# A two-layer transformer kernel: denominators in spare value columns, a stacked rank table, rank products and maxima by whole units

## The chip, the cores and the metric

The kernel runs on one core of a Trainium2 chip. Its time is the device time of one execution in microseconds (us). Five engines work beside each other, each through its own queue in order: TensorE (PE: matmuls into the PSUM memory), VectorE (DVE), ScalarE (ACT), GpSimd (POOL), and SyncE (SP), which here only starts transfers. They meet at semaphores. TensorE's clock has two levels, 1.2 and 2.4 GHz; the granted clock of a stretch is told as a share of 2.4 GHz.

## The reference

The input is x, 16 batches of 256 tokens of width 128. Each of two layers normalises x and adds an attention and a mixture of experts, both of the normalised x:

```
x = x + attn0(norm(x)) + experts0(norm(x))     # causal, 16 heads of 8; scores clipped to +-10; top-1 of 8 experts
x = x + attn1(norm(x)) + experts1(norm(x))     # 16 heads; 38 key offsets; gate; top-2 of 8 experts and a shared one
```

In the first layer's attention `softmax(clip(q.k) + mask) . v` is taken per head and projected by Wout. In the second a query sees only the keys at offsets 0 to 32, 48, 64, 96, 128 and 192 behind it; each offset has a bias per head, `alpha = softmax(q.k * scale + pos_bias)`, and the result is gated: `(alpha . v) * sigmoid(xn @ Wgate.T + bgate) @ Wout.T + bout`.

## The kernel before

**Layout.** Eight steps of two batches (512 tokens) per layer; step s holds batches n = 2s and 2s+1. The 16 heads are 8 pairs; the two heads of a pair lie on partitions 0 to 63 and 64 to 127. A batch's scores are computed transposed (keys on partitions in blocks of 64, queries along the columns, causal parts only) in five units i = 0 to 4 of 1024 columns (two PSUM banks): units 0 to 3 hold two pairs each, w = 0 and 1, with key blocks 0, 1 and 3; unit 4 holds block 2 of all pairs. q and k are split in three bf16 parts stacked over 48 contraction rows, so a score product (L1512) has 48 or 51 rows and 64 columns, and the two heads of a pair run in two quarters of the array.

**First layer.** Scores alternate between `psS[0]` and `psS[1]`; ScalarE takes the exponential (L1261), VectorE clips (`clip`, L677), and TensorE forms the weighted sums (`weigh`, L1549) in three parts k: k = 0 follows units 0 and 1, k = 1 units 2 and 3, k = 2 unit 4. A weighted sum has the values (`vals`, 128 rows of keys by 32 columns) as the stationary operand and the probabilities as the moving one, in f32. There is one group of 32 partitions of `psN` for two pairs: pair 2g fills its first 16 rows (two heads of 8), pair 2g+1 the other 16, each with zeros in the other's columns of `vals`. Columns 0 to 255 of `psN` get the sums. The same moving columns then go through the array again with `ones_pad` as the stationary operand, which puts each head's denominator on each of its 8 rows, in columns 256 to 511. `finish` (L679) takes the reciprocal of the denominators and multiplies; `out_project` (L1554) applies Wout, `add_out` (L695) adds the result to `X`.

**Second layer.** The softmax needs the largest score of a row ahead, and gets it by ranking: `rank(m, i)` (L1721) forms batch m's scores the other way round (queries on partitions, keys along the columns) in `psS[0]`, again in five units, and adds a table of position biases, `query_parts`, as two bf16 parts k by an identity product (L1748, L1751: `ident16`, 128 rows by 128 columns, against the high part and then the low part). The table differs between the even and odd head of a pair, so it stands on partitions 0 to 63 for the one and 64 to 127 for the other. A unit is worked in two halves w, one PSUM bank each; a half waits for the maximum of the same bank of the unit before. `maxima` (L932) reduces each half (L936) from 512 columns to 8; `negate` (L939) joins them, and `turn_maxima` (L1755), ScalarE and a transfer put the negated maxima, in three bf16 parts, under q as rows 48 to 50. `score1` (L1710) then forms the real scores in `psS[1]`, the only buffer for them; `add_bias` (L914) adds the key table (L922, L928) and frees it; ScalarE takes the exponential in place. The gate is `eg = exp(-(xn @ Wgate + bgate))` (`gate_out`, L1348), and `finish` divides by `(1 + eg) * denominator`.

**Order.** Each engine's order is written out by hand. `body1` of TensorE (L1813) goes, for the first batch of a step: rank 0 of the batch ahead, weigh 1 and the waits for the former batch, `turn` of normalised tokens, rank 1, gate, score 0, weigh 2, rank 2, projection (q, k) of two steps ahead, score 1, rank 3, score 2, rank 4, values, score 3, out projection of the former batch, weigh 0, turn of the maxima, score 4; the second batch the same without gate, projection and values. VectorE (L1050): maxima 0 and 1, bias 0, maxima 2, bias 1, split of q and k, finish of the former batch, maxima 3, streaming and moments of a coming step (first five of the batches at least), bias 2, maxima 4, negate, addition, bias 3, normalisation, bias 4. Ahead of the first step all five units of batch 0 are ranked (L1809).

**Table and routing.** `load_table` (L328) loads the biases of the keys and of the queries mirrored, 2048 columns of f32 on 128 partitions each; in step 1 of the first layer POOL turns and splits them in four passes (`split_tables`, L500). In step 2 VectorE chooses the first layer's experts (`choose0`, `weights0`, `slots0`, L780 to L810) between its clips; POOL then scatters the 32 tiles of normalised tokens (`scatter0`, L512, one indirect transfer each) and loads the experts' tokens (`load_expert`), which TensorE needs at the start of step 5 (`turn_expert`). POOL also casts parts of q and k for every step (`low`, L483).

Of the kernel before, what the change touches and what calls it, by code (L numbers as in the profile page):

```python
# [15 lines left out]
ALU = mybir.AluOpType  # L16
# [48 lines left out]
def build(nc, x, wqkv0, wout0, wg0, w_exp0, b_exp0, wqkv1, bqkv1, wout1, bout1, wgate1, bgate1, pos_bias,  # L65
# [9 lines left out]
    with ctx:  # L75
# [10 lines left out]
        ident16 = sb("ident16", [P, P], BF16)  # L86
        cap = sb("cap", [P, 2 * T])
# [17 lines left out]
        query_parts = tables[:, TW:2 * TW].bitcast(BF16).rearrange("p (k a c) -> p k a c", k=2, a=PAIRS)  # L105
# [71 lines left out]
        ones_pad = sb("ones_pad", [P, 2, VW])  # L177
# [3 lines left out]
        rden = sb("rden", [P, T])  # L181
# [16 lines left out]
        scored, exp_done, clipped, weighed = sem("scored"), sem("exp_done"), sem("clipped"), sem("weighed")  # L198
        rden_done, heads_done, out_ps, x_done = sem("rden_done"), sem("heads_done"), sem("out_ps"), sem("x_done")
# [11 lines left out]
        neg_step, gated, lined, bias_added = sem("neg_step"), sem("gated"), sem("lined"), sem("bias_added")  # L211
# [55 lines left out]
        def _(sp):  # L267
# [60 lines left out]
            def load_table(to, a, done):  # L328

                for h2 in range(2):  # L330
                    sp.dma_start(to[BLK * h2:BLK * (h2 + 1)],
# [117 lines left out]
        def _(pool):  # L449
# [27 lines left out]
            for u in range(VB):  # L477
                last = pool.memset(vals[u][:], 0.0)
# [21 lines left out]
            def split_tables():  # L500
# [3 lines left out]
                pool.wait_ge(query_table_in, 32)  # L504
                pool.wait_ge(table_step, 1)
                pool.tensor_copy(query_parts[:, 0], backward(turned_query)).then_inc(table_step, 1)
                pool.wait_ge(table_step, 2)
                pool.tensor_tensor(turned_query, turned_query, backward(query_parts[:, 0]), ALU.subtract).then_inc(table_step, 1)
                pool.wait_ge(table_step, 3)
                pool.tensor_copy(query_parts[:, 1], backward(turned_query)).then_inc(table_step, 1)  # L510
# [38 lines left out]
            def body(s, first, last):  # L549
# [7 lines left out]
                if s == 1:  # L557
                    split_tables()
# [65 lines left out]
        def _(dve):  # L624
# [54 lines left out]
            def finish(u, n):  # L679

                dve.wait_ge(weighed, 3 * n + 3)
# [1302 lines left out]
```

## Time and profile before

| | us |
|---|---|
| median of 3 runs | 1048.02 (1043.74 to 1049.31) |
| profiled execution | 1051.18 |
| its span, first to last instruction | 1049.4 |
| TensorE busy | 824.4 (79%), 10,514 matmul records |
| VectorE busy | 596.1 (57%), 1,360 |
| ScalarE busy | 355.5 (34%), 589 |
| GpSimd busy | 308.5 (29%), 315 |
| mean granted TensorE clock | 0.862 |

The profiled execution is one run of its own and need not be the median. An f32 matmul stands in the trace as two records, a bf16 one as one. Busy times of an engine are unions over its overlapping instructions, so four matmuls in four column groups count once. Times in the rows are us from the span's start unless marked ns.

### The profile page before, as it was taken

What the parts mean: (1) busy time and instruction counts of PE and PEld (TensorE: products, weight loads), DVE (VectorE), ACT (ScalarE), POOL (GpSimd) and SP (SyncE); (2) the same over time, 40 slices, a digit from 0 to 9 for tenths busy, and PEclk for the clock granted to TensorE, in tenths of its full rate; (3) what the DMA queues carried; (4) which work ended last, traced back from release to release, by engine and by line L of the source; (5) the groups of instructions that cost most, each with busy time, mean ns of one, the idle gap of its engine ahead of it and who ended that gap; (6) DMA issues with size and microseconds to landing.
All of it is one profiled execution on the core that took longest, in us unless ns stands there. A gap on an engine that the chain in (4) does not pass through costs nothing.

```text
span 1049.4 us, 26009 instructions
## 1 busy us (share of the span) xinstructions
PE 824.4 (79%) x10514; PEld 602.2 (57%) x10514; DVE 596.1 (57%) x1360; ACT 355.5 (34%) x589; POOL 308.5 (29%) x315
## 2 busy tenths in 40 slices
PE   3575978738874788888988888989868999999980
PEld 1354856526642465555755555666647888887650
DVE  3488588817662677777657777777642222221432
ACT  3553244514532133243222322232233333333320
POOL 5235017833164131301010102777000000002775
PEclk8588698969985788898978888888879999999995
DMA  6967455657118424424230606241013666663222
GB/s 184 200 152 175 101 111 117 144 115 182 54 42 179 84 72 86 121 54 131 48 76 3 122 3 109 73 115 56 7 48 101 199 189 188 195 193 102 73 81 72
DMA packets 101794, 114.21 MB, mean 109 GB/s; under 512 B 12019, under 2 KB 88288, under 8 KB 98528
## 3 DMA queue, kind: packets, MB, share of 16 engines
q1 hardware_dynamic: 94272, 96.01, 38.4%
q0 software_dynamic: 7424, 16.79, 5.5%
q8 instruction: 74, 1.21, 0.5%
q14 instruction: 24, 0.20, 0.1%
HBM read 71.43 MB, written 46.18 MB: 112 GB/s over the span
## 4 chain that ended last, share of the span: by engine, by line
PE 46%; DVE 18%; POOL 13%; issue 10%; DMA 6%; ACT 4%; SPq 4%; DVEq 0%; POOLq 0%; ACTq 0%
PE psN L1549 10%; POOL tables L619 6%; PE psS L1512 5%; PE psS L1748 5%; PE psN L1933 4%; PE psS L1742 4%; DMA tables<-in_L_ffn_w 4%; POOL x_slots L519 3%; DVE wide_all L928 3%; DVE rden L687 3%; PE psA L1482 2%; PE psS L1923 2%; ACT XN L1210 2%; DVE granules L936 2%; PE psA L1461 2%
## 5 line engine op out<-in xcount | busy, mean ns | idle before, releaser
L1366 ACT ACTIVATE wide_all<-wide_all 128x1024 f32<-128x1024 f32 x80 | 84.5, 1057 | 230.4 <-DVE wide_all L928 211.2
L1549 PE MATMUL psN<-wide_all,vals 128*32 128x192 f32 (+3 forms) x2048 | 134.3, 337 | 12.9 <-DVE wide_all L677 4.9
L936 DVE TENSOR_REDUCE granules<-psS 128x8 f32<-128x512 f32 x160 | 106.2, 685 | 62.9 <-PE psS L1748 60.5
L677 DVE SCALAR_TENSOR_TENSOR wide_all<-wide_all,cap 128x1024 f32<-128x1024 f32 x80 | 101.0, 1278 | 63.9 <-ACT wide_all L1261 62.1
L1512 PE MATMUL psS<-qs,ks 48*64 48x256 bf16 (+7 forms) x2048 | 111.0, 249 | 30.2 <-DVE wide_all L928 19.0
L619 POOL DMA_INDIRECT tables<-y_slots,slots_at x64 | 61.2, 956 | 247.5 <-DMA y_slots<-tables 228.3
L1512 PEld LDWEIGHTS psS<-qs,ks 48*64 48x64 bf16 (+1 forms) x2048 | 89.9, 114 | 68.5 <-issue 27.9
L1549 PE MATMUL psN<-wide_all,ones_pad 128*32 128x192 f32 (+3 forms) x2048 | 125.3, 327 | 0.0
L1742 PE MATMUL psS<-ks,qs 48*64 48x128 bf16 (+3 forms) x1024 | 68.8, 247 | 43.4 <-DVE granules L936 36.8
L1261 ACT ACTIVATE wide_all<-psS 128x1024 f32<-128x1024 f32 x80 | 81.2, 1024 | 63.1 <-PE psS L1512 62.9
L1431 ACT ACTIVATE wide_all<-psS,tables 128x256 f32<-128x256 f32 x160 | 62.9, 475 | 105.2 <-PE psS L1923 56.2
L928 DVE TENSOR_TENSOR wide_all<-psS,tables 128x512 f32<-128x512 f32 (+2 forms) x192 | 86.2, 504 | 19.4 <-PE psS L1512 19.4
L486 POOL CAST q_parts<-q_rest 128x512 bf16<-128x512 f32 x16 | 9.9, 622 | 279.3 <-DVE q_rest L663 213.2
L1549 PEld LDWEIGHTS psN<-wide_all,vals 128*32 128x32 f32 x2048 | 60.2, 118 | 43.3 <-issue 12.1
L1748 PE MATMUL psS<-tables,ident 128*128 128x256 bf16 (+2 forms) x768 | 82.0, 245 | 1.9 <-issue 1.9
L1742 PEld LDWEIGHTS psS<-ks,qs 48*64 48x64 bf16 x1024 | 42.5, 111 | 68.3 <-DVE granules L936 41.9
L1549 PEld LDWEIGHTS psN<-wide_all,ones_pad 128*32 128x32 f32 x2048 | 65.6, 121 | 25.1 <-issue 10.6
L1933 PE MATMUL psN<-tables,wide_all 128*128 128x128 f32 x640 | 79.4, 277 | 0.0
L1923 PE MATMUL psS<-tables 128*128 128x256 f32 x320 | 75.6, 380 | 0.9 <-DVE tables L1121 0.9
L1933 PEld LDWEIGHTS psN<-tables,wide_all 128*128 128x128 f32 x640 | 74.5, 192 | 1.3
L596 POOL DMA_INDIRECT x_slots<-XN,slots_at x64 | 61.7, 965 | 19.4 <-issue 19.4
L1748 PEld LDWEIGHTS psS<-tables,ident 128*128 128x128 bf16 x768 | 55.4, 100 | 18.2 <-issue 3.3
(245 smaller groups left out, 1167.3 us busy)
## 6 DMA issues: line engine op xcount, KB each, us to landing
tables<-in_L_ffn_w SPq DMA_DIRECT2D x80, 256.0 KB, 3.0
qs<-scr_q SPq DMA_DIRECT2D x32, 384.0 KB, 6.4
ks<-scr_k SPq DMA_DIRECT2D x32, 384.0 KB, 9.7
scr_q<-q_parts SPq DMA_DIRECT2D x32, 192.0 KB
scr_k<-k_parts SPq DMA_DIRECT2D x32, 192.0 KB
tables<-x_slots SPq DMA_DIRECT2D x40, 128.0 KB, 2.2
y_slots<-tables SPq DMA_DIRECT2D x40, 128.0 KB, 2.9
scr_q<-q_parts SPq DMA_DIRECT2D x32, 128.0 KB
```

What stands on the lines that cost most here:

```text
L619: pool.indirect_dma_start(picked[:, t, k, :], None, y_slots, bass.IndirectOffsetOnAxis(ap=slots_at[:, k, t:t + 1], axis=0))\
L677: dve.scalar_tensor_tensor(out=to, in0=to, scalar=CLIP_LO, in1=top, op0=ALU.max, op1=ALU.min).then_inc(clipped, 1)
L928: last = dve.tensor_tensor(to[:, :, at:at + width], psS[1][:, :, at:at + width], key_table[:, p0:p0 + 3:2, 0:width], ALU.add)
L936: dve.tensor_reduce(out=granules[:, 16 * i + 8 * w:16 * i + 8 * (w + 1)], in_=psS[0][:, w, :].rearrange("p (g c) -> p g c", c=BLK), axis=A ...
L1261: act.activation(probs[i].rearrange("p (a c) -> p a c", a=2), psS[(UNITS * n + i) % 2][:], ACT.Exp, scale=SCALE).then_inc(exp_done, 1)
L1366: act.activation(probs[i], probs[i], ACT.Exp).then_inc(exp_done, 1)
L1512: last = pe.matmul(ps[r:r + BLK, w, at:at + width], kb[r:r + rows, p, t0 + BLK * b:t0 + BLK * (b + 1)], qb[r:r + rows, p, t0 + BLK * b:t0 ...
L1549: last = pe.matmul(psN[u][VW * g:VW * (g + 1), to:to + width], stationary, probs[i][:, from_:from_ + width], start=(k == 0 and b == 0 and ...
L1742: pe.matmul(psS[0][r:r + BLK, w, at:at + width], qb[r:r + HROWS, p, t0 + BLK * b:t0 + BLK * (b + 1)], kb[r:r + HROWS, p, t0:t0 + width], s ...
L1748: last = pe.matmul(psS[0][:, w, at:at + width], ident16[:], query_parts[:, k, p, T - width:T], start=False, stop=True, skip_group_check=True)
L1923: pe.matmul(psS[u][:, c // 2, c % 2 * SLOTS:(c % 2 + 1) * SLOTS], block_bufs["w1", u][:, c * P:(c + 1) * P], block_bufs["xT", u], start=Tr ...
L1933: last = pe.matmul(psN[u][:, t * D:(t + 1) * D], wide[u][:, c * SLOTS + t * P:c * SLOTS + (t + 1) * P], block_bufs["w2", u][:, c * D:(c + ...
```

## The change

Three edits, and what they need.

1. **Denominators.** Every pair gets its own columns of `psN` (pair 2g+a the columns a*256 on), its 16 values stand in columns 0 to 15 of its 32 value columns, and columns 16 and 17 hold ones for the keys of the first and of the second head. The products with `ones_pad` go. `finish` transposes 32x32 blocks of all 512 columns out of PSUM, so that a head's denominator stands beside its values, takes the reciprocal of 32 numbers a partition, multiplies in two operations and transposes back. The buffer `psN` is free after the first transpose (`heads_turned`). The gate becomes `tanh(x/2) + 1` times the heads, with 0.5 in Wout.
2. **Rank table.** `query_parts[:, h2]` holds for head h2 of the pairs the high part on partitions 0 to 63 and the low part on 64 to 127, so one product of 128 rows by 64 columns (`two_ident`, two identities of 64 stacked) adds both parts; there is one for each head. The table of the second head is loaded and split in step 2 of the first layer: three more passes on POOL, two more transfers.
3. **Whole units.** `rank` forms a unit over both banks (score products of both halves, then the identity products) and waits for the whole maximum of the unit before; `maxima` reduces 1024 columns at once.

```diff
-        query_parts = tables[:, TW:2 * TW].bitcast(BF16).rearrange("p (k a c) -> p k a c", k=2, a=PAIRS)
+        query_parts = tables[:, TW:2 * TW].bitcast(BF16).rearrange("p (h a c) -> p h a c", h=2, a=PAIRS)
...
+        heads_T = sb("heads_T", [P, 2, T // 32, 32])
+        rden = sb("rden", [P, T // 32, 2, 2])
+        divided = sb("divided", [P, T // 32, 2, 2, DK])
+        ungated = heads_T[:, 0].rearrange("p q r -> p (q r)")
...
-                    load_table(turned_key, 0, key_table_in)
-                    load_table(turned_query, 1, query_table_in)
+                    load_table(turned_key, 0, (0, 1), key_table_in)
+                    load_table(turned_query, 1, (0, 0), query_table_in)
...
+                if s == 1:
+                    sp.wait_ge(table_step, 4)
+                    load_table(turned_query, 1, (1, 1), query_table_in)
...
             for u in range(VB):
-                last = pool.memset(vals[u][:], 0.0)
+                pool.memset(vals[u][:, :, :, 0:2 * DK], 0.0)
+                pool.memset(vals[u][:, :, :, 2 * DK + 2:VW], 0.0)
...
+            def split_query_table(h2):
+
+                pool.wait_ge(query_table_in, 32 * (h2 + 1))
+                pool.wait_ge(table_step, 3 * h2 + 1)
+                pool.tensor_copy(query_parts[:, h2], backward(turned_query)).then_inc(table_step, 1)
+                pool.wait_ge(table_step, 3 * h2 + 2)
+                pool.tensor_tensor(turned_query, turned_query, backward(query_parts[:, h2]), ALU.subtract).then_inc(table_step, 1)
+                pool.wait_ge(table_step, 3 * h2 + 3)
+                pool.tensor_copy(query_parts[BLK:P, h2], backward(turned_query[BLK:P])).then_inc(table_step, 1)
+                pool.wait_ge(table_step, 3 * h2 + 4)
...
                 if s == 1:
-                    split_tables()
+                    split_key_table()
+                    split_query_table(0)
+                if s == 2:
+                    split_query_table(1)
...
             def finish(u, n):
 
                 dve.wait_ge(weighed, 3 * n + 3)
+                dve.transpose(heads_T[:].rearrange("p a q r -> p (a q r)"), psN[u][:]).then_inc(heads_turned, 1)
+                dve.wait_ge(heads_turned, n + 1)
+                dve.reciprocal(rden[:], heads_T[:, :, :, 2 * DK:2 * DK + 2].rearrange("p a q h -> p q a h")).then_inc(rden_done, 1)
+                dve.wait_ge(rden_done, n + 1)
+                for a in range(2):
+                    dve.tensor_tensor(divided[:, :, a], heads_T[:, a, :, 0:2 * DK].rearrange("p q (h d) -> p q h d", d=DK),
+                                      bass.AP(tensor=rden[:].tensor, offset=rden[:, :, a, :].offset,
+                                              ap=[[T // 8, P], [4, T // 32], [1, 2], [0, DK]]), ALU.mult).then_inc(divided_done, 1)
+                dve.wait_ge(divided_done, 2 * n + 2)
+                turned = divided[:].rearrange("p q a h d -> p (q a h d)")
                 if layer[0]:
+                    dve.transpose(ungated, turned).then_inc(ungated_done, 1)
+                    dve.wait_ge(ungated_done, n + 1 - B)
                     dve.wait_ge(eg_out, n // 2 - NS + 1)
-                    dve.scalar_tensor_tensor(out=rden[:], in0=eg[n // 2 % 3][:, u * T:(u + 1) * T], scalar=1.0,
-                                             in1=psN[u][:, T:2 * T], op0=ALU.add, op1=ALU.mult).then_inc(gated, 1)
-                    dve.wait_ge(gated, n - B + 1)
-                    dve.reciprocal(rden[:], rden[:]).then_inc(rden_done, 1)
+                    dve.wait_ge(out_ps, n)
+                    dve.scalar_tensor_tensor(out=heads[:], in0=eg[n // 2 % 3][:, u * T:(u + 1) * T], scalar=1.0, in1=ungated,
+                                             op0=ALU.add, op1=ALU.mult).then_inc(heads_done, 1)
                 else:
-                    dve.reciprocal(rden[:], psN[u][:, T:2 * T]).then_inc(rden_done, 1)
-                dve.wait_ge(rden_done, n + 1)
-                if n:
-                    dve.wait_ge(out_ps, n)
-                dve.tensor_tensor(heads[:], psN[u][:, 0:T], rden[:], ALU.mult).then_inc(heads_done, 1)
+                    if n:
+                        dve.wait_ge(out_ps, n)
+                    dve.transpose(heads[:], turned).then_inc(heads_done, 1)
...
-                for w in range(2):
-                    dve.wait_ge(ranked, 2 * (UNITS * m + i) + w + 1)
-                    dve.tensor_reduce(out=granules[:, 16 * i + 8 * w:16 * i + 8 * (w + 1)],
-                                      in_=psS[0][:, w, :].rearrange("p (g c) -> p g c", c=BLK), axis=AX.X, op=ALU.max).then_inc(maxed, 1)
+                dve.wait_ge(ranked, UNITS * m + i + 1)
+                dve.tensor_reduce(out=granules[:, 16 * i:16 * (i + 1)], in_=psS[0][:].rearrange("p a (g c) -> p (a g) c", c=BLK),
+                                  axis=AX.X, op=ALU.max).then_inc(maxed, 1)
...
-                act.activation(eg[step % 3][:], psA[:], ACT.Exp, scale=-1.0, bias=bqkg[:, 2:3]).then_inc(eg_out, 1)
+                act.activation(eg[step % 3][:], psA[:], ACT.Tanh, scale=0.5, bias=bqkg[:, 2:3]).then_inc(eg_out, 1)
...
                 for b, at, group in cells:
                     width = T - BLK * b
-                    for part in range(2):
-                        to = part * T + BLK * b
-                        for g, (p, i, w) in enumerate(group):
-                            from_ = w * 2 * T + (p // 2 * P if at is None else at)
-                            stationary = vals[n % VB][:, b, p, :] if part == 0 else ones_pad[:, p % 2, :]
-                            last = pe.matmul(psN[u][VW * g:VW * (g + 1), to:to + width], stationary, probs[i][:, from_:from_ + width],
...
+                    to = a * T + BLK * b
+                    for g, (p, i, w) in enumerate(group):
+                        from_ = w * 2 * T + (p // 2 * P if at is None else at)
+                        last = pe.matmul(psN[u][VW * g:VW * (g + 1), to:to + width], vals[n % VB][:, b, p, :],
+                                         probs[i][:, from_:from_ + width], start=(k == 0 and b == 0), stop=(k == 2),
+                                         skip_group_check=True)
...
+                if m or i:
+                    pe.wait_ge(maxed, UNITS * m + i)
+                if i < 4:
+                    cells = [(w, pair_of(i, w), b, at) for b, at in RANK_BLOCKS for w in range(2)]
+                else:
+                    cells = [(p % 2, p, 1, p // 2 * P) for p in range(PAIRS)]
+                for c, (w, p, b, at) in enumerate(cells):
+                    width = BLK * (b + 1)
+                    for h2 in range(2):
+                        r = BLK * h2
+                        pe.matmul(psS[0][r:r + BLK, w, at:at + width], qb[r:r + HROWS, p, t0 + BLK * b:t0 + BLK * (b + 1)],
+                                  kb[r:r + HROWS, p, t0:t0 + width], start=(c < 2), stop=True, skip_group_check=True)
+                if i < 4:
+                    for w, p, b, at in cells:
                         width = BLK * (b + 1)
                         for h2 in range(2):
+                            last = pe.matmul(psS[0][BLK * h2:BLK * (h2 + 1), w, at:at + width], two_ident[:],
+                                             query_parts[:, h2, p, T - width:T], start=False, stop=True, skip_group_check=True)
```

VectorE also writes the ones and zeros of columns 16 and 17 (16 small memsets) and `two_ident` (two copies) in place of `ones_pad`.

## Rows read from the trace of the kernel before

**Rows 1.** Busy us (count) of PE, PEld, DVE, ACT, POOL; clock, DMA share, GB/s

```profile
137.00:160.00 23.00, 15.87 (x352) 12.46 (x352) 21.94 (x45) 9.95 (x14) 4.17 (x4) 0.96 0.68 136
...
160.00:226.00 66.00, 41.37 (x856) 30.54 (x856) 42.15 (x41) 25.52 (x32) 48.92 (x42) 0.81 0.61 135
...
351.00:781.00 430.00, 359.98 (x5322) 250.54 (x5322) 307.17 (x742) 130.97 (x176) 104.42 (x110) 0.85 0.30 70
```

**Rows 2.** Waits from 340 to 780 us: us in total, times, longest

```profile
DVE granules L936 <- PE psS L1748: 60.5, 64, 11.4
```

**Rows 3.** Timeline of VectorE, second layer: start, us, line, operation, count, [idle]

```profile
423.91 0.41 DVE L684 SCALAR_TENSOR_TENSOR rden<-eg,psN 128x256 f32<-128x256 f32 x1
...
426.48 1.28 DVE L936 TENSOR_REDUCE granules<-psS 128x8 f32<-128x512 f32 x2
...
430.24 1.35 DVE L928 TENSOR_TENSOR wide_all<-psS,tables 128x512 f32<-128x512 f32 x3
...
431.51 1.28 DVE L936 TENSOR_REDUCE granules<-psS 128x8 f32<-128x512 f32 x2
...
440.34 1.28 DVE L936 TENSOR_REDUCE granules<-psS 128x8 f32<-128x512 f32 x2
...
464.18 1.28 DVE L936 TENSOR_REDUCE granules<-psS 128x8 f32<-128x512 f32 x2
...
476.13 1.35 DVE L928 TENSOR_TENSOR wide_all<-psS,tables 128x512 f32<-128x512 f32 x3 [1.67 <-PE psS L1512]
...
495.10 1.28 DVE L936 TENSOR_REDUCE granules<-psS 128x8 f32<-128x512 f32 x2
...
714.10 1.28 DVE L936 TENSOR_REDUCE granules<-psS 128x8 f32<-128x512 f32 x2
...
735.16 1.28 DVE L936 TENSOR_REDUCE granules<-psS 128x8 f32<-128x512 f32 x2
```

**Rows 4.** Timeline of TensorE at the first experts of layer 1

```profile
226.42 1.08 PE L1609 MATMUL psA<-ident,tables 128*128 128x128 f32 x4 [22.32 <-DMA tables<-x_slots]
```

**Rows 5.** Timeline of TensorE, two experts' products one batch apart

```profile
268.98 1.16 PE L1617 MATMUL psN<-w0T,tables 128*128 128x128 f32 x8 [0.88 <-DVE tables L820]
...
283.02 1.16 PE L1617 MATMUL psN<-w0T,tables 128*128 128x128 f32 x8 [0.88 <-DVE tables L820]
```

**Rows 6.** Timeline of TensorE, second layer

```profile
440.68 0.64 PE L1549 MATMUL psN<-wide_all,vals 128*32 128x256 f32 x8
...
442.55 0.41 PE L1742 MATMUL psS<-ks,qs 48*64 48x256 bf16 x6
...
444.32 0.63 PE L1512 MATMUL psS<-qs,ks 51*64 51x256 bf16 x12
...
444.88 0.43 PE L1549 MATMUL psN<-wide_all,vals 128*32 128x128 f32 x8
...
467.04 0.63 PE L1455 MATMUL psA<-ident,XN 128*128 128x128 f32 x4 [0.57 <-ACT XN L1210]
```

**Rows 7.** The chain of waits, in order of time: a set of weighted sums

```profile
434.97 3.34 PE psN L1549 x48
```

**Rows 8.** Timeline of VectorE, first layer: a reciprocal of 32

```profile
147.76 0.35 DVE L793 RECIPROCAL rs<-rs 128x32 f32<-128x32 f32 x1
```

**Rows 9.** Timelines of TensorE and VectorE, ranks ahead of the first step

```profile
338.89 0.63 PE L1742 MATMUL psS<-ks,qs 48*64 48x256 bf16 x6 [6.56 <-issue]
...
349.31 0.69 DVE L936 TENSOR_REDUCE granules<-psS 128x8 f32<-128x512 f32 x1 [0.19 <-PE psS L1751]
```

**Rows 10.** Timelines of POOL and VectorE, table passes in step 1

```profile
95.52 2.01 POOL L506 CAST tables<-tables 128x2048 bf16<-128x2048 f32 x1
...
101.73 1.89 POOL L510 CAST tables<-tables 128x2048 bf16<-128x2048 f32 x1
...
97.64 4.17 DVE L846 SCALAR_TENSOR_TENSOR bias_f<-bias_b,ident,bias_f 3x128 f32<-3x128 bf16 x1
```

**Rows 11.** Timeline of ScalarE ahead of the second layer's experts

```profile
775.96 1.28 ACT L1420 ACT_TABLE_LOAD   x1
```

More of the change, by code:

```diff
@@ L326, in load_maxima, with load_table @@
                     sp.dma_start(qs[n // 2 % 2][at:at + 3, :, n % 2 * T:(n % 2 + 1) * T], mT[:, h2, :]).then_inc(m_in, 16)
-            def load_table(to, a, done):
-                for h2 in range(2):
-                    sp.dma_start(to[BLK * h2:BLK * (h2 + 1)],
+            def load_table(to, a, heads_at, done):
+                for u, h2 in enumerate(heads_at):
+                    sp.dma_start(to[BLK * u:BLK * (u + 1)],
                                  bass.AP(tensor=scr_line.tensor, offset=scr_line.offset + (a * H + h2) * LINE,
@@ L703, in _ @@
             normalise(0)
-            dve.memset(ones_pad[:], 0.0).then_inc(ones_done, 1)
-            dve.wait_ge(ones_done, 1)
-            for j in range(2):
+            for u in range(VB):
                 for h2 in range(2):
-                    at = 2 * DK * j + DK * h2
-                    last = dve.memset(ones_pad[BLK * h2:BLK * (h2 + 1), j, at:at + DK], 1.0)
-            last.then_inc(ones_done, 1)
+                    rows = slice(BLK * h2, BLK * (h2 + 1))
+                    for h in range(2):
+                        dve.memset(vals[u][rows, :, :, 2 * DK + h:2 * DK + h + 1], float(h == h2))
+            dve.wait_ge(masks_done, 1)
+            for h2 in range(2):
+                rows = slice(BLK * h2, BLK * (h2 + 1))
+                dve.tensor_copy(two_ident[rows, :], ident[rows, rows])
             dve.memset(ones3[:], 1.0).then_inc(ones_done, 1)
@@ L1594, in _ @@
             pe.wait_ge(wt1_done, WT1)
[L1595 removed]
+            pe.wait_ge(ones_done, 1)
             pe.wait_ge(masks_done, 3)
@@ L1727, in rank @@
                     pe.wait_ge(exp_done, UNITS * B)
[L1728 removed]
+                    pe.wait_ge(table_step, 7)
                 qb, kb, t0 = qs[n // 2 % 2], ks[n // 2 % 2], n % 2 * T
[L1730 to L1738 removed]
+                if m or i:
+                    pe.wait_ge(maxed, UNITS * m + i)
@@ new lines, in rank @@
+                if i < 4:
[4 more added lines that the diff above has]
+                    width = BLK * (b + 1)
+                    for h2 in range(2):
+                        r = BLK * h2
+                        pe.matmul(psS[0][r:r + BLK, w, at:at + width], qb[r:r + HROWS, p, t0 + BLK * b:t0 + BLK * (b + 1)],
+                                  kb[r:r + HROWS, p, t0:t0 + width], start=(c < 2), stop=True, skip_group_check=True)
@@ L1753, in rank @@
-                    last.then_inc(ranked, 1)
+                            last = pe.matmul(psS[0][BLK * h2:BLK * (h2 + 1), w, at:at + width], two_ident[:],
+                                             query_parts[:, h2, p, T - width:T], start=False, stop=True, skip_group_check=True)
+                else:
+                    for w in range(2):
+                        for h2 in range(2):
+                            last = pe.matmul(psS[0][BLK * h2:BLK * (h2 + 1), w, :], two_ident[:],
+                                             query_parts[:, h2, w:PAIRS:2, P:T], start=False, stop=True, skip_group_check=True)
@@ L1755, in turn_maxima @@
+                last.then_inc(ranked, 1)
             def turn_maxima(m):
```

60 lines of the change are left out of this document (14 added, 46 removed).

## The prediction

> **What bounds the kernel now.** I read the busy times by stage first, then the waits of the second attention layer, then the engines' timelines there. By stage [rows 1]: from 160 to 226 us no engine is full, the second layer's attention (351 to 781) has TensorE busy 360 of 430 us and VectorE 307, and the experts behind it (781 to the end) are TensorE work that the change doesn't touch. In the second layer neither engine is the bound alone: VectorE waits 60.5 us for rank products [rows 2], and TensorE waits in turn for its maxima and bias additions, since the scores have one PSUM buffer. Three consecutive first maxima stand at 440.34, 464.18 and 495.10: a batch without projection takes 23.84, one with it 30.92, a step of two 54.76. Late, where nothing is streamed or projected, a batch takes 21.06 (714.10 to 735.16) [rows 3].
>
> In the first layer three things count. POOL's run of 32 scatters, one for each tile of tokens, sets the stretch up to 226: TensorE stands 22.32 us for the experts' tokens, which come only after them [rows 4]. Those scatters wait for slot numbers, which VectorE works out at the end of an unbroken run (21.94 of the 23 us from 137 to 160 [rows 1]). From 226 to 288 the experts' bias additions tie TensorE and VectorE into a cycle of 14.04 us a batch, four times (the products at 268.98 and 283.02 end one [rows 5]).
>
> **The weighted sums.** Each of 32 batches loses half of its matmuls. Units 0 and 1 took 1.87 us (440.68 to 442.55, with 24 matmuls in 48 records), the same three groups twice [rows 6]; without ones 0.93 goes for each of the two, and by their columns 0.45 for the third: 2.3 us a batch at 2.4 GHz. Four column groups of 32 already run at once in these rows; this doesn't change. At 1.2 GHz a set costs 3.34 [rows 7], so 1.7 goes.
>
> **The rank products.** A unit is two halves, together 1.77 us (442.55 to 444.32 [rows 6]). Its identity products stream 1024 columns a half, 2048 a unit; stacked, two 64-column groups share the columns, 1024. If they run at once, the unit is like two score units, and one of those takes 0.56 (444.32 to 444.88 [rows 6]): 1.13, so 0.64 less, 80 times 51 us of TensorE work. If they ran one after the other the saving would be a switch between tilings only, about 0.1. I take 1.13, as the weighted sums' groups of 128 rows do overlap. The Trainium skill ("TensorEngine Tiling (Array Packing)", Restrictions and Gotchas) rules out fast weight load under column tiling, against this change, which makes a 128-column load of the identity two of 64. By that rule loads could bind; but the score unit's twelve 64-column loads are inside its 0.56, and by the row the sum stays.
>
> **VectorE.** Two half maxima take 1.28 [rows 3]; one over 1024 elements is estimated at 1.22, 1.13 to the next instruction, so hardly cheaper, and it starts only when the whole unit is ranked. Finish took 2.57 (423.91 to 426.48 [rows 3]). New: a transpose of 512 PSUM columns, for which no row stands; I take it like a reduction of that size, 0.69 (half of the 1.28 and the overlap; bounds 0.42, as a 256-column operation, and 2.2, four cycles an element). Then a reciprocal of 32 elements, 0.35 [rows 8], two products of 128 elements (an operation of 256 took 0.41 at 423.91 [rows 3]; 0.3 each estimated), the transpose back and the gate, both of 256 elements, 0.41 each: 2.45 in all. Saved 0.1, bounds 0.4 gained and 2.5 lost. Gate, wT1 and value copies are of the old sizes.
>
> **A batch of the second layer, walked through.** Time runs from the first maxima M0; R is a rank unit, S a score unit, AB the bias addition (1.27, from 430.24 to 431.51 [rows 3]). Without projection: M0 ends 1.2, R1 needs all of it and runs 1.3 to 2.5 (W, the weighted sums, is already done in M0's shadow, where it used to be in R1's way); M1 2.55 to 3.7, AB0 to 4.9; R2 was issued at 3.9, so M2 5.1 to 6.2, AB1 to 7.5, finish to 9.9, M3 to 11.1; streaming and moments bring AB2 to start at 13.6 (M3 to AB2 took 3.76 [rows 3]), AB2 to 14.9, M4 to 16.0, negation to 17.5, add 17.85, AB3 19.1, normalisation 20.0, S4 and AB4 to 21.4 at full clock. With the 1.2 GHz that the row at 434.97 [rows 7] shows behind such waits, S4 and R0 take twice as long: 22.6. So 21.4 to 22.6 for 23.84. With projection: R1 still waits for ScalarE's normalisation and the turn (467.04 and its 0.57 wait [rows 6], so R1 begins 3.4 us after M0), then gate, S0, R2, projection and S1 stand on the path (AB1 at 10.25; now 476.13 less 464.18, 11.95 [rows 3]), split and finish to 15.3, M3, streaming to 19.0, AB2, M4, negation to 22.9, then to 26.6 or, at the low clock in the second half, 27.8, for 30.92. A step: 48.0 to 50.4 for 54.76, 4.4 to 6.8 less. The late batch: the same chain without streaming gives 18.7 for 21.06, 4.8 a step. Over eight steps at 5 this is 40. I take off 4 for the steps with logits and routing chains on VectorE, which don't shrink, and 3 for the clock: **33 us less**, bounds 18 and 48.
>
> **Before the first step** ranks stand alone: ten half maxima end at 350.0, begun at 338.9 [rows 9], overlapped over two banks. Now unit and maximum alternate: 1.13 + 0.1 + 1.22 + 0.1 is 2.6, at the low clock 3.5. Five units at 3.0 make 15 for 11.1: **4 us more**, bounds 2 and 6.5.
>
> **First layer.** Up to 137 us sums stand on the chain seven times, three at full clock (0.93, 0.93, 0.45) and four at the low one (1.7 each), 9 at most. Half of that could go into waits for clips; TensorE is nearly gapless there, so I take 7.5. Eight value memsets for four on POOL cost 0.4.
> Against it stands the second query table. POOL's three passes (95.52 to the end of the third, 103.62, so 8.1 [rows 10]) now run once more in step 2, in VectorE's unbroken run. In step 1 they held it: between the first and the third stands a 3x128 operation of 4.17 [rows 10]. If they hold it whole: 8.1; if not at all: 0. I take 6.5, since reductions and additions from PSUM are other kinds. The Trainium skill ("SBUF — State Buffer", Who interferes with whom) has one lock for the pair, held the whole instruction, taken by VectorE with two SBUF inputs or a two-port mode, never by a reduction. The 4.17 agrees; by the rule the sum is 6.5, by the row alone 8.1. The added table load (1 MB, issued by SP behind step 1's other transfers, with nothing due behind it before step 2's projection) hides in the time until POOL needs it, past 137; without that cover it would add to the same run. Scatters then start about 1 earlier; their 32 issues are fixed. **1 us less**, bounds 7 less and 7 more.
> From 226 to 288 the cycle holds the third set (0.45), one full set (0.93) and finish with 0.1: 1.5 of 14.04, four times, **6 less**. The last two batches run beside POOL's store and gathers, which set the next start: nothing.
>
> **The sum.** -33 + 4 - 1 - 6 = -36 on the profiled 1051.18 us: 1015. The runs' median, 1048.02, is 3 lower: **1012 us**. Its own range is 995 to 1030.
>
> **Rivals.**
> *The clock eats it, slower than before.* TensorE does 11 us less in a step and waits more. The clock is now 0.85 in this layer and 0.81 from 160 to 226 [rows 1]. Were it at 1.2 GHz throughout, the projected batch would add turn 0.5, R1 and R2 1.8, gate 0.9, S0 and S1 1.0, projection 1.8 and end at 33.8, the other at 23.5: 57.3 a step, 2.5 more than now; with 6.5 before the first step and 4 won from 226: about 1065. It decides where three quarters of the path's products run low, a mean near 0.64. Against it: the stretch from the turn to S1 stays dense. Chance 0.07. *Partly*, near 0.75: step gain 2.5, total 1033, chance 0.16.
> *The transpose is slow* (2.2 and 1.1 us): 2.2 more a finish, in 20 places on the path, +44: 1056. For it: no row; against it: nothing. The point is 1.8 us a finish. Chance 0.04.
> *The 64-column groups don't overlap*: rank saves 0.1 instead of 0.64, and on the path perhaps two units of five: 1.1 a batch back, 1030. Chance 0.05.
> *More than thought* (POOL doesn't hold VectorE, clock stays): 990. Chance 0.13.
> The forecast itself: 0.50.
>
> **Numbers.** The range 990 to 1046 leaves out the slow cases and some of the last. A measurement tells about 0.5%, 5 us. Faster 0.86, same 0.04, slower 0.10.
>
> **What would show it.** Rank units of about 1.1 us, weighted sets of 0.95, 8,466 TensorE instructions for 10,514; finish near 2.45, a transpose at 0.69; M0 to M0 about 22 and 27 us; a shorter wait behind M0; POOL's passes near 140 with VectorE operations stretched beside them; the experts' tokens within 3 us of 226; the rank prelude near 15 us. I am wrong if the second layer's mean clock falls under 0.75, if its attention takes over 415 us, or if the first scatter is over 7 us late.

## The result and the profile after

The changed kernel takes 1031.13 us (median of 4 runs, 1029.76 to 1036.40) against 1047.18 (4 runs, 1043.74 to 1049.31) beside it: ratio 0.986, 95% interval 0.981 to 0.990. It is 16 us faster; the forecast was 36. On another chip the same pair gave 1032.07 and 1054.84, ratio 0.980 (0.977 to 0.982). Kernels that ran on different chips are compared below by their ratio to the kernel before, which leaves some 0.5% open, and by stages of one profile each; two profiles of the same code differ by some 3 us in the second layer's attention (386.9 and 390.1 for the changed kernel).

The counts came as forecast: 8,466 matmul records, VectorE at 595.4 us busy (596.1 before), ScalarE 590 instructions with the same two table loads, so Tanh brought none. TensorE's busy time fell by 88 us to 736.8, its mean granted clock from 0.862 to 0.809. By stage, the columns as in [rows 1]:

```profile
137.00:160.00 23.00, 9.43 (x154) 7.12 (x156) 21.79 (x43) 8.75 (x12) 5.51 (x3) 0.72 0.43 75
160.00:226.00 66.00, 34.18 (x600) 24.44 (x600) 42.06 (x55) 25.37 (x32) 48.79 (x42) 0.78 0.57 130
351.00:760.00 409.00, 299.76 (x4299) 219.26 (x4299) 304.01 (x724) 130.24 (x176) 104.40 (x110) 0.77 0.31 72
```

In the second layer TensorE is busy 73% of the time where it was 84%, at 0.77 for 0.85, and VectorE 74% where it was 71%: the stretch shortened by far less than TensorE's work. The waits from 350 to 760 us (total, times, longest) say where TensorE stands now:

```profile
PE psS L1763 <- DVE granules L961: 64.3, 33, 5.2
DVE granules L961 <- PE psS L1769: 41.3, 23, 11.2
```

VectorE's wait for rank products fell from 51.6 to 41.3 us (the 60.5 of [rows 2] has the ranks ahead of the first step in it), TensorE's wait for maxima, 36.8 before, is 64.3. The two take turns. The purest case stands ahead of the first step (TensorE, then VectorE: start, us, line, operation, idle before and its releaser):

```profile
338.06 1.06 PE L1763 MATMUL psS<-ks,qs 48*64 48x256 bf16 x12 [1.32 <-DVE granules L961]
339.06 1.07 PE L1769 MATMUL psS<-tables,two_ident 128*64 128x256 bf16 x12
...
340.16 1.22 DVE L961 TENSOR_REDUCE granules<-psS 128x16 f32<-128x1024 f32 x1 [2.15 <-PE psS L1769]
343.54 1.23 DVE L961 TENSOR_REDUCE granules<-psS 128x16 f32<-128x1024 f32 x1 [2.15 <-PE psS L1769]
```

3.38 us a unit, TensorE idle 1.32 of them and at 1.2 GHz in the rest (a pair of rows of 1.06 and 1.07; at 2.4 GHz the same pair takes 0.63 and 0.64).

Where the 21.4 us between the two profiles (1049.4 to 1028.0) come from:

| stretch | forecast | measured | by which starts (before, after) |
|---|---|---|---|
| to the first experts' tokens | -1 | +1.2 | 226.42, 227.57 |
| from there to the first maximum | -6 | -4.9 | 340.53, 336.78 |
| to the first addition of position biases | +4 | +5.2 | 364.00, 365.43 |
| to the last one (second layer's attention) | -33 | -22.7 | 773.57, 752.33 |
| to the end | 0 | -0.2 | |

### The profile page after: what moved, and what is told of

It is laid out like the page before. It is cut to its first block, busy times and chain, and to the rows that moved or that the text cites. A ratio compares the mean times of both kernels' runs of the same rounds, so it can differ in the third digit from the quotient of the medians.

```text
span 1028.0 us, 21939 instructions
## 1 busy us (share of the span) xinstructions
PE 736.8 (72%) x8466; PEld 549.6 (53%) x8466; DVE 595.4 (58%) x1389; ACT 354.6 (34%) x590; POOL 314.3 (31%) x322
## 4 chain that ended last, share of the span: by engine, by line
PE 35%; DVE 24%; POOL 13%; issue 10%; DMA 7%; ACT 5%; SPq 5%; DVEq 0%; POOLq 0%; ACTq 0%
POOL tables L634 6%; PE psS L1537 5%; DVE wide_all L954 4%; DVE granules L961 4%; PE psN L1956 4%; POOL x_slots L531 4%; PE psN L1572 3%; PE psS L1763 3%; DMA tables<-in_L_ffn_w 3%; PE psS L1769 2%; ACT XN L1235 2%; PE psA L1507 2%; PE psS L1946 2%; PE psA L1486 2%; DVE wide_all L692 2%
## 5 line engine op out<-in xcount | busy, mean ns | idle before, releaser
L1537 PE MATMUL psS<-qs,ks 48*64 48x256 bf16 (+7 forms) x2048 | 118.9, 260 | 34.8 <-DVE wide_all L954 19.1
L1537 PEld LDWEIGHTS psS<-qs,ks 48*64 48x64 bf16 (+1 forms) x2048 | 96.0, 121 | 81.3 <-issue 32.3
L961 DVE TENSOR_REDUCE granules<-psS 128x16 f32<-128x1024 f32 x80 | 97.6, 1220 | 65.3 <-PE psS L1769 55.9
L1572 PE MATMUL psN<-wide_all,vals 128*32 128x192 f32 (+3 forms) x2048 | 109.8, 353 | 14.0 <-DVE wide_all L692 8.6
L1763 PE MATMUL psS<-ks,qs 48*64 48x128 bf16 (+3 forms) x1024 | 61.4, 268 | 77.3 <-DVE granules L961 69.6
L1763 PEld LDWEIGHTS psS<-ks,qs 48*64 48x64 bf16 x1024 | 50.6, 127 | 89.1 <-DVE granules L961 65.7
L1946 PE MATMUL psS<-tables 128*128 128x256 f32 x320 | 75.6, 380 | 1.3 <-DVE tables L1146 1.3
L611 POOL DMA_INDIRECT x_slots<-XN,slots_at x64 | 61.5, 961 | 19.4 <-issue 19.4
L1946 PEld LDWEIGHTS psS<-tables 128*128 128x128 f32 x320 | 57.8, 190 | 7.8 <-DVE tables L1146 1.5
L1159 DVE COPY tables<-psN 128x256 f32<-128x256 f32 x40 | 17.0, 424 | 59.5 <-PE psN L1956 59.5
L479 POOL TENSOR_TENSOR rstd<-var_eps,minus_half 128x4 f32<-128x4 f32 x16 | 19.3, 1207 | 97.8 <-DVE var_eps L655 97.6
L531 POOL DMA_INDIRECT x_slots<-XN,slots_at x32 | 39.2, 1227 | 26.6 <-issue 26.6
## 6 DMA issues: line engine op xcount, KB each, us to landing
qs<-scr_q SPq DMA_DIRECT2D x32, 384.0 KB, 6.3
ks<-scr_k SPq DMA_DIRECT2D x32, 384.0 KB, 9.8
```

The costliest lines, as they stand in the source:

```text
L531: pool.indirect_dma_start(x_slots, bass.IndirectOffsetOnAxis(ap=slots0_at[:, t:t + 1], axis=0), XN[:, t, :], None).then_inc(slots0_in, 16)
L961: dve.tensor_reduce(out=granules[:, 16 * i:16 * (i + 1)], in_=psS[0][:].rearrange("p a (g c) -> p (a g) c", c=BLK), axis=AX.X, op=ALU.max) ...
L1537: last = pe.matmul(ps[r:r + BLK, w, at:at + width], kb[r:r + rows, p, t0 + BLK * b:t0 + BLK * (b + 1)], qb[r:r + rows, p, t0 + BLK * b:t0 ...
L1572: last = pe.matmul(psN[u][VW * g:VW * (g + 1), to:to + width], vals[n % VB][:, b, p, :], probs[i][:, from_:from_ + width], start=(k == 0 a ...
L1763: pe.matmul(psS[0][r:r + BLK, w, at:at + width], qb[r:r + HROWS, p, t0 + BLK * b:t0 + BLK * (b + 1)], kb[r:r + HROWS, p, t0:t0 + width], s ...
L1946: pe.matmul(psS[u][:, c // 2, c % 2 * SLOTS:(c % 2 + 1) * SLOTS], block_bufs["w1", u][:, c * P:(c + 1) * P], block_bufs["xT", u], start=Tr ...
```

## The experiments

All were timed beside the kernel before. "Tokens", "first maximum" and "additions" (first to last addition of position biases: 409.6 us before, 386.9 after) are read from each kernel's profile.

**Edit 3 undone.** Rank units and maxima by halves, with the stacked table and the new sums:

```diff
-                if m or i:
-                    pe.wait_ge(maxed, UNITS * m + i)
...
+                for w in range(2):
+                    unit = 2 * (UNITS * m + i) + w
+                    if unit >= 2:
+                        pe.wait_ge(maxed, unit - 1)
...
```

> The changed kernel with edit 3 undone: ranks and maxima by halves of one bank each, each half waiting only for the maximum of its own bank; denominators and stacked table stay. Theory A (the alternation of whole unit and whole maximum ate the gain): the ranks ahead of the first step, 14.8 us from first to last maximum, go back to about 10, and each of 15 batches gains 0.5 to 1 us where VectorE waits for a rank unit; 1031 falls to 1011 to 1018. Theory B (the low clock ate it, whatever the order of ranks): 6 us less from the stretch ahead of the first step, else nothing, 1024 to 1026, with the clock still near 0.81. A reverse outcome, 1031 or more, would say that one reduction of 1024 and fewer waits are worth as much as the overlap.

Measured: 0.974 (0.970 to 0.978), 5 to 12 us under the full change's 0.980 and 0.986; its clock is 0.807, no higher. The additions take 380.8, from the first maximum to the first of them pass 24.6 us for 28.7. The places are those of theory A, the second layer's batches among them, where theory B had nothing; the size is about half of A's 13 to 20 us (6.1 us in the additions, 0.4 a batch). The rows that show the overlap, VectorE ahead of the first step:

```profile
337.30 0.69 DVE L962 TENSOR_REDUCE granules<-psS 128x8 f32<-128x512 f32 x1 [0.44 <-PE psS L1772]
338.43 0.69 DVE L962 TENSOR_REDUCE granules<-psS 128x8 f32<-128x512 f32 x1 [0.44 <-PE psS L1772]
```

A half every 1.13 us, 2.27 a unit for 3.38. TensorE is at 1.2 GHz in both (here six score products take 0.63, at full clock 0.41).

**Edit 1 alone.** Old table with two identity products, ranks by halves.

> The kernel before with edit 1 alone (spare value columns, transposing finish); old rank table with two identity products, ranks by halves. If the sums that stood on the path were worth what the forecast gave them (first layer 7.5, the cycle from 226 to 288 us 6, second layer some 10): 1047 falls to 1022 to 1026, which is under the full change's 1031 and makes edit 3 a loss. If the sums were hidden behind other work or their time came back as a lower clock: 1037 to 1043, and the full change's gain came from edits 2 and 3.

Measured: 0.977 (0.972 to 0.981), so with a third of the change at least level with all of it. Additions 394.8, that is 14.8 less. And the first layer, whose second table pass is gone too:

```profile
220.88 1.09 PE L1619 MATMUL psA<-ident,tables 128*128 128x128 f32 x4 [26.80 <-DMA tables<-x_slots]
```

The changed kernel's row:

```profile
227.57 1.09 PE L1632 MATMUL psA<-ident,tables 128*128 128x128 f32 x4 [26.69 <-DMA tables<-x_slots]
```

Tokens at 220.88 for 226.42: in this pair of profiles the sums alone gave 5.5 us there, and with the second table pass they are at 227.57, 6.7 later. (All profiles together put the sums lower, at 3.5: see below on the first layer.)

**Finish ahead of the split.**

> The changed kernel, but in the second layer VectorE does the former batch's finish ahead of the split of q and k instead of behind it. In the six batches with a projection the two products and the gate of finish took 0.97 and 0.85 us in place of 0.49 and 0.42 while POOL cast q and k. Theory A (this hold stands on the path): 0.9 each, 5 us less, 1026, and the two operations are back at 0.49 and 0.42. Rival (the hold moves to the operations behind the split, or the split is late for the loads of q and k): 1031 within 2.

Measured: 0.981 (0.977 to 0.985), no gain. The changed kernel's finish in a projected batch (first fence) has its two products at 0.97 and its gate at 0.85, while POOL casts q and k; in the variant (second fence) finish is at 0.49 and 0.42, but the streaming behind the split is held instead:

```profile
421.22 0.97 DVE L702 TENSOR_TENSOR divided<-heads_T,rden 128x128 f32<-128x128 f32 x2
422.22 0.45 DVE L708 STREAM_TRANSPOSE heads_T<-divided 128x256 f32<-128x256 f32 x1
422.70 0.85 DVE L712 SCALAR_TENSOR_TENSOR heads<-eg,heads_T 128x256 f32<-128x256 f32 x1
...
475.60 1.13 DVE L855 SCALAR_TENSOR_TENSOR X<-acc,gate,X 128x128 f32<-128x128 f32 x4
```

```profile
478.73 2.20 DVE L855 SCALAR_TENSOR_TENSOR X<-acc,gate,X 128x128 f32<-128x128 f32 x3
479.62 1.58 DVE L855 SCALAR_TENSOR_TENSOR X<-acc,gate,X 128x128 f32<-128x128 f32 x2
```

The streaming takes from 478.73 to 481.20, 2.5 for 1.13. The rival holds: the hold goes to the next operation of VectorE that has two inputs in SBUF. The Trainium skill ("SBUF — State Buffer", Who interferes with whom) has VectorE contend with GpSimd's reads when both its inputs lie in SBUF and, outside its two-port modes, not when at most one does; these rows agree (the old finish read PSUM at 0.41 in all 16 batches), and so does the transpose in between, 0.45 in either case.

**Every sum twice.**

> The changed kernel with every weighted-sum product issued twice, sums and denominators doubled alike: 2048 more matmuls, 2.3 us more TensorE work a batch at 2.4 GHz, 32 batches. Theory B (TensorE's lower granted clock, 0.81 for 0.86, took the gain back): the clock comes back to 0.85 or more, rank and score products of the second layer get faster, and the time rises by 10 us at most: 1031 to 1041. Theory A (path and order set the time, the clock only follows): the sums put back on the path cost 7 in the first layer, 6 from 226 to 288 us and 10 or more in the second, 1052 to 1060.

Measured: 1.002 (0.999 to 1.005), 1.6 to 2.2% over the full change (17 to 24 us, where theory A had 21 to 29 and theory B at most 10); tokens at 232.40, first maximum 349.79, additions 400.0. The clock from 351 to 760 us stayed at 0.77. So sums do stand on the path, as theory A says, if for somewhat less than it had, and more work where TensorE is busy anyway doesn't bring the second layer's clock back.

**Full change again, and edit 3 alone.**

> The changed kernel unaltered, beside the next three on one chip, so that they can be compared with it at the same chip's speed. 0.986 of the kernel before, within 0.980 to 0.991. No theory turns on it.

> The kernel before with edit 3 alone: whole units over two banks, old table and old sums. Theory A (alternating whole unit and whole maximum costs): with the old table a rank unit is 1.77 us, so the alternation is longer than in the full change; the ranks ahead of the first step take 5 to 7 us more, the second layer's attention 8 to 16 more, the clock unchanged near 0.86: ratio 1.012 to 1.022. Rival (what halves gained was a matter of the lower clock that only the full change has, so edit 3 costs nothing at 0.86): the stretch ahead of the first step alone, ratio 1.003 to 1.007.

Measured: 0.980 (0.977 to 0.982) for the full change, additions 390.1, tokens 228.17; edit 3 alone 1.007 (1.005 to 1.010), 8 us slower than before. Neither number of theory A is hit: from the first maximum to the first addition 32.0 us for 23.5, more than expected, the additions 413.0 for 409.6, far less. Edit 3 is a loss by itself, at a clock of 0.853. The rival's range, 1.003 to 1.007, is met at its end, and its place too: the loss lies ahead of the first step, and the 3.4 us in the additions are no more than two profiles of one kernel differ by. So it isn't shown that edit 3 costs anything in the second layer's batches beside the old sums and the old table.

**TensorE kept busy in two waits.** Products into columns that nobody reads:

```diff
+                    keep_busy(psA, 6)
                     turn(NS + 2 * at + 2)
...
                 score1(n, 2)
+                if not first and not last:
+                    pe.wait_ge(heads_turned, n)
+                    keep_busy(psN[1], 8)
                 rank(m + 1, 4)
```

> The changed kernel with TensorE kept busy in two of its waits of the second layer: six bf16 products of 512 columns ahead of the turn of normalised tokens (it waits 2 to 3.5 us there) and eight of them ahead of rank unit 4 of a projected batch (it waits 5.2 us), into PSUM columns that are free then; nothing reads them. Theory B (the low clock behind such waits is on the path): the gate product comes back from 2.1 to 1.1, the turn, rank 1, rank 4, score 3 behind them to their sizes at 2.4 GHz; the mean clock of 351 to 760 us rises from 0.77 to 0.85 or more, and the time falls by 6 to 20 us against the changed kernel. Theory A (order sets the time): within 3 us of the changed kernel though the clock rises, or above it by the filler's own length.

Measured: 0.972 (0.969 to 0.974), 1024.90 for 1032.07, 7 us won by work that computes nothing; the additions take 382.0 for 390.1, the clock from 351 to 740 us is 0.82 for 0.76. TensorE around the longest wait, unaltered and with filler:

```profile
422.96 1.06 PE L1763 MATMUL psS<-ks,qs 48*64 48x128 bf16 x16 [5.20 <-DVE granules L961]
423.95 1.07 PE L1774 MATMUL psS<-tables,two_ident 128*64 128x512 bf16 x4
```

```profile
420.79 1.67 PE L1839 MATMUL psN<-tables,ident 128*128 128x512 bf16 x7 [1.53 <-DVE heads_T L697]
424.46 0.64 PE L1763 MATMUL psS<-ks,qs 48*64 48x128 bf16 x16 [2.00 <-DVE granules L961]
425.02 0.62 PE L1774 MATMUL psS<-tables,two_ident 128*64 128x512 bf16 x4
```

Rank unit 4 is at 1.2 GHz after 5.20 us of idleness and at 2.4 behind the filler. Theory B holds for 7 us: the clock is a second share of the loss. Two of its signs failed: the layer's clock was to reach 0.85, and the gate product was to return to full clock, but it stays at the low one in five of seven steps, as in the unaltered kernel beside it (2.08). So it was probably the eight products ahead of rank unit 4 that did it; this kernel was not run with them alone.

**Halves, and no second pass on POOL.** POOL splits both heads in step 1, and SP exchanges two blocks of 64 partitions:

```diff
+                    sp.dma_start(spare_rows, query_parts[BLK:P, 0]).then_inc(swapped, 16)
+                    sp.wait_ge(swapped, 16)
+                    sp.dma_start(query_parts[BLK:P, 0], query_parts[0:BLK, 1]).then_inc(swapped, 16)
+                    sp.wait_ge(swapped, 32)
+                    sp.dma_start(query_parts[0:BLK, 1], spare_rows).then_inc(swapped, 16)
```

> Ranks and maxima by halves, and the second head's table not loaded and split by POOL in step 2: POOL splits both heads in step 1 as the kernel before did, in three passes, and three transfers of 64 partitions exchange the low part of the one and the high part of the other. Denominators and stacked table stay. If POOL's second three passes held VectorE's run ahead of the scatters for 6.7 us (experts' tokens at 227.1 with them, 220.9 in the kernel without them), the tokens are there at 220 to 222 and the whole is 5 to 7 us under the halves alone: ratio 0.966 to 0.970 to the kernel before. Rival (the gathers and expert loads behind POOL's scatters set the time, or the exchange holds SP's queue): ratio 0.972 to 0.976.

Measured: 0.964 (0.961 to 0.966), 1015.79 for the full change's 1032.07 on the same chip, better than expected. The difference by stage: tokens 219.36 for 228.17 (8.8, the second table pass), first maximum to first addition 24.8 for 28.0 (3.2), additions 384.2 for 390.1 (5.9), the last two for edit 3. What held VectorE in step 2 of the changed kernel, POOL above VectorE:

```profile
135.83 4.11 POOL L519 TENSOR_TENSOR tables<-tables 128x2048 f32<-128x2048 f32 x1
...
136.06 4.16 DVE L812 TENSOR_TENSOR routes<-logit,rs 128x256 f32<-128x256 f32 x1
140.25 2.79 DVE L692 SCALAR_TENSOR_TENSOR wide_all<-wide_all,cap 128x1024 f32<-128x1024 f32 x1
```

A 256-column subtraction (L812), at 0.42 in the kernel before, took 4.16.

**Edit 2 alone, and the best version.**

> The kernel before with the stacked rank table alone: 64-column identity products, ranks by halves, the table rearranged by three transfers; the old sums and the old finish. A rank unit falls from 1.77 to about 1.1. If edits add (0.9766 for the denominators alone, 0.9638 for both with the transfers): ratio 0.984 to 0.990, the second layer's additions of position biases (first to last) 14 us shorter than 409.6. Rival (the table pays only once the sums are out of the way of the rank products): 0.993 to 1.000.

Measured: 0.991 (0.988 to 0.995), additions 399.0, 10.6 less. It lies between the two expectations, and the edits roughly add: 14.8 and 10.6 make 25.4 in the additions, both together gave 25.4 to 28.8.

> Halves with the exchange by transfers, unaltered, beside the two with filler on one chip: ratio 0.961 to 0.967.

> Halves with the exchange, with filler products in both waits (ahead of the turn of normalised tokens, six; ahead of rank unit 4 of a projected batch, eight). If the clock's share of the loss and the order's share are separate: 5 to 9 us under halves with the exchange, as in the changed kernel (7), so about 1008 where that is 1015; the clock from 351 to 740 us at 0.81 or more for 0.77. Rival (with halves VectorE is the bound of a batch, so the clock is off the path): within 2 us of it.

> The same with the eight filler products ahead of rank unit 4 alone. The wait of 4.7 to 5.2 us there is the longest of a step and the row behind it shows rank 4, score 3, out projection and the sums at 1.2 GHz: if that is where the clock costs, this keeps three quarters of what both fillers give; if it is the shorter wait ahead of the turn (the gate product at 2.1 for 1.1 us), it keeps a third or less.

Measured on one chip: 0.967 (0.964 to 0.970) without filler, 1015.58; **0.955 (0.951 to 0.959) with both, 1002.67**; 0.958 (0.955 to 0.962) with the one ahead of rank unit 4, 1008.13. The filler gives 13 us here, more than in the full change and than the 5 to 9 expected; the products ahead of rank unit 4 alone give 7, over half of it, between the two expectations, and the intervals of the two overlap. The clock from 351 to 740 us went from 0.76 to 0.80, the additions from 384.0 to 372.8 (376.5 with the one). With both it is the fastest kernel of the study, 2.5 to 3.1% under the changed one.

## Why the prediction was wrong

**Right.** Direction, counts and most sizes. Rank units at 2.4 GHz are 0.63 and 0.64 in overlapping rows, 1.13 together, as forecast; so the 64-column groups do run at once. The transpose of 512 PSUM columns was estimated at 0.69 and took 0.70; finish takes 2.5 us in a batch without projection, for the forecast 2.45 and 2.57 before. A weighted set's row is 1.08 at 2.4 GHz. POOL's second passes lie at 133.67 to 141.97 and hold VectorE. Batches without a projection, walked at 21.4 to 22.6 for 23.84, take 22.51 (435.77 to 458.28); over seven of them 15.0 us were won, 2.15 each. The experts' cycle (14.04 in the one read, 14.3 on the mean of three from 240.22 to 283.02) became 13.0 (three from 241.22 to 280.29), so 1.2 less each and not 1.5.

**The step that failed: "Over eight steps at 5 this is 40".** It gave all eight steps the gain of the one walked, and the late ones twice the gain of a batch without projection; the first batch of a late step was never walked. Measured by the first maxima, the four first batches with a normalisation or logits in them (1, 3, 5, 7) gave 5.5 us together, 1.4 each, where the walk had 3.1 to 4.3; the three late ones without (9, 11, 13) took 81.1 for 80.0, where 2.4 less each was forecast; the last of them has the gate product, but no projection. In these the first rank unit waits for no normalisation, and before it ran beside the maxima. VectorE and TensorE at batch 9 of the kernel before (first fence) and after (second):

```profile
582.23 1.29 DVE L936 TENSOR_REDUCE granules<-psS 128x8 f32<-128x512 f32 x2
584.06 0.69 DVE L936 TENSOR_REDUCE granules<-psS 128x8 f32<-128x512 f32 x1 [0.54 <-PE psS L1748]
584.95 0.69 DVE L936 TENSOR_REDUCE granules<-psS 128x8 f32<-128x512 f32 x1 [0.19 <-PE psS L1748]
...
583.07 0.41 PE L1742 MATMUL psS<-ks,qs 48*64 48x256 bf16 x6 [1.29 <-DVE granules L936]
...
584.74 1.10 PE L1780 MATMUL psA<-XNT,wT 128*128 128x512 f32 x2
```

```profile
568.83 1.22 DVE L961 TENSOR_REDUCE granules<-psS 128x16 f32<-128x1024 f32 x1
572.24 1.23 DVE L961 TENSOR_REDUCE granules<-psS 128x16 f32<-128x1024 f32 x1 [2.18 <-PE psS L1769]
...
570.20 1.00 PE L1763 MATMUL psS<-ks,qs 48*64 48x256 bf16 x12 [3.33 <-DVE granules L961]
571.13 1.07 PE L1769 MATMUL psS<-tables,two_ident 128*64 128x256 bf16 x12
572.13 1.90 PE L1803 MATMUL psA<-XNT,wT 128*128 128x512 f32 x2
```

The second unit's maxima end 4.6 us after the first's begin, where it was 3.4. TensorE, through with its sums early, stands idle for 3.33 us in place of 1.29: VectorE is still at its routing operations, and then TensorE may touch neither bank until the whole maximum is done. It runs the rank unit and the gate product that follow at 1.2 GHz (the unit 1.93 for the 1.13 of full clock, the product 1.90 for 1.10). The walk had this wait, but took it at a batch in which normalisation hid it, and gave this stretch full clock.

Both causes are at work there, as the variants show for these three batches together: 81.1 and 83.0 in two profiles of the full change, 76.9 to 78.6 with edit 3 undone (three profiles), 75.6 with the filler alone, 72.4 with both (82.2 with edit 1 alone, the old table's longer units in halves). Only with both does the forecast gain of some 7 us appear. For the batches 1, 3, 5 and 7 neither explains the shortfall: they take 120.7 to 126.2 together in every variant of the full change, sums doubled or not, for 128.8 before, where the walk had 12 to 17 less (ahead of the 4 taken off for routing). What holds them stays open.

**The clock term was mis-sized.** 3 us were taken off; the filler shows 7 to 8 in the full change (and 13 with halves). The rival "Partly" (mean near 0.75, 2.5 us a step, 1033, chance 0.16) came nearest, with 0.77, 2.6 a step and 1031; but the clock makes up less than half of the missing gain, so it came near by luck, for a mixture of reasons.

**Edit 3 was mis-sized.** The serial alternation stood in the walk and in "4 us more" for the ranks ahead of the first step (measured 5.2, of which 3.2 to 4.1 are edit 3), but the walk was never done a second time with halves, so that the edit's own share was not seen to be negative. Undone it gives 6 more in the second layer: the single reduction saves 0.06 us a unit (1.22 for 1.28), the lost overlap costs 1.1 a unit where nothing else fills it.

**The first layer.** The term of the sums was too large, and one pair of profiles hides how much. With one and the same first layer the experts' tokens come up to 4.5 us apart from profile to profile, some of them from different chips. On the mean they stand at 224.7 with the old sums (three profiles), 221.3 with the new sums and no second pass (five), 228.2 with both (five of the changed first layer): the sums gave 3.5 for the 7.5 forecast, and the second pass took 6.9 for 6.5. Together +3.4 for -1, of which the pair compared above shows +1.2; from the tokens to the first maximum -4.9 for -6.

**The VectorE price of finish.** The forecast's 2.45 held in batches without a projection; with one it is 3.4, since two products and the gate now read SBUF on both inputs beside POOL's casts. That is 0.9 in five batches (the expectation above counted six, but the first has no finish ahead of it); since moving it away won nothing, whether it is on the path at all stays open, as the streaming took its place.

Summed over the second layer: 33 forecast, 22.7 measured; 6 for edit 3 and 4 to 5 for the clock beyond the 3 allowed for make up the 10, and with both removed the additions are 36.8 us shorter than before (409.6 to 372.8), as much as the 33 and the 3 for the clock. So the total is accounted for, its split by batch is not: the batches without a projection gave more than walked, the early ones with it less.

**Two slips of the sum, without effect.** The rival with the clock at 1.2 GHz throughout adds up to about 1070 by its own terms and not 1065 (8 times 2.5, 6.5 and -4 on 1048), and finish with the slow transpose would lose 2.1 and not 2.5.

## What to carry to other kernels

When an edit joins two half-size producer and consumer steps into one on a single buffer, price the lost overlap at every place the pair stands, not at the one place where another wait hides it; halving an instruction count that costs 0.06 us each is no gain against it. Bundled edits should be tried singly: two of these three were worth 3.3 to 3.6% with the table rearranged by transfers, and the third cost 0.5 to 1.2%. Where TensorE sits idle for microseconds in a dependent chain, a few products into free PSUM columns are a cheap test of what the clock costs, and can stay in.

## What the runs showed of the hardware

- A block transpose on VectorE of 128x512 f32 out of PSUM takes 0.70 us, of 128x256 in SBUF 0.45: within 0.03 us of a reduction of that size (0.69, 0.42). The one in SBUF took 0.45 beside POOL's operations too.
- Eight bf16 products of 512 columns in a 5.2 us wait kept the following unit at 2.4 GHz (0.64 for 1.06), and in the kernel by halves they alone were worth 7 us; issuing every weighted sum twice, in stretches that were busy already, left the clock of the layer at 0.77.
- POOL's casts and subtractions stretch operations of VectorE with two SBUF operands 2 to 10 times (0.49 to 0.97, 0.42 to 0.85, 0.42 to 4.16), and reordering VectorE moved the stretch to the next such operation (the streaming, 1.13 to 2.5).
